# Reordering ScalarE's work per tile in a fused FFN, attention, FFN kernel, with a second transpose bank and an output projection summed in SBUF

### What is the reference?

```python
x = x + 0.5 * ffn(layernorm(x))
x = x + attn(layernorm(x))
x = x + 0.5 * ffn(layernorm(x))

# attn: 16 heads, 512 rows, two softmaxes of depth 64 per head
Q = einsum('bse,hec->bhsc', X, Wq) + bq;  K = ... Wk, bk;  V = einsum('bse,hed->bhsd', X, Wv) + bv
A1 = Q[..., :64] @ K[..., :64].T / 8
A2 = Q[..., 64:] @ K[..., 64:].T / 8
Pr = softmax(A1) - lam * softmax(A2)
Y = concat_heads(Pr @ V) @ Wo + bo
attn = layernorm(Y) * 0.2               # with gamma and beta
# ffn: sum over 8 experts of (silu(x @ Wg) * (x @ Wu)) @ Wd, width 512
```

### Which lines change?

In a step ScalarE now does the exponentials of the tile first, then the rounding of the projection, and then the copy. Before, it did the copy, the rounding, the exponentials. Even tiles are turned through psT, odd ones through psY, and a turn waits for the copy of the tile before last. The output projection of all pairs but the last two goes to psM, from where VectorE adds it into an SBUF tile (`turn_T`), six of them. The last two stay in psY, and VectorE adds the two sums at the end, where ScalarE made the copy before. The output projection of a pair is one step later, and each use of psM waits for the readers of the one before.

```diff
--- before.py
+++ after.py
@@ -158,8 +158,8 @@
         m.sem(n) for n in ("e1_scaled", "e2_dve", "e2_pool", "probs_dve", "probs_pool"))
     probs_T, copied_act, copied_dve = m.sem("probs_T"), m.sem("copied_act"), m.sem("copied_dve")
     pv_done, o_hi_done, o_lo_done, wo_done = m.sem("pv_done"), m.sem("o_hi_done"), m.sem("o_lo_done"), m.sem("wo_done")
-    y_T_done, y_turned, y_scaled, residual_done, x2_done = (
-        m.sem(n) for n in ("y_T_done", "y_turned", "y_scaled", "residual_done", "x2_done"))
+    y_added, y_T_done, y_turned, y_scaled, residual_done, x2_done = (
+        m.sem(n) for n in ("y_added", "y_T_done", "y_turned", "y_scaled", "residual_done", "x2_done"))
 
     NORMS = [("z", 0, 0), ("z", 0, 1), ("z", 1, 0), ("z", 1, 1), ("y", 0, 0), ("y", 0, 1), ("z", 2, 0), ("z", 2, 1)]
 
@@ -249,7 +249,7 @@
 
 
     WEIGH = [(13, 13), (15, 13), (17, 14), (19, 14)]
-    O_HIGH, O_LOW, O_PROJECT = (20, 15), (21, 16), (22, 17)
+    O_HIGH, O_LOW, O_PROJECT, Y_ADD = (20, 15), (21, 16), (23, 17), (24, 18)
 
     LAST = PAIRS - 1
     ORDER = [(h, qt) for h in range(2 * LAST) for qt in range(QT)] + [(2 * LAST + n, qt) for half in tiles for n in range(2) for qt in range(QT)[half]]
@@ -287,7 +287,7 @@
         if i >= SPARE_T:
             n, bank = divmod(i - SPARE_T, 2)
             return psA[n][:, bank].rearrange("p (k q) -> p k q", q=P)
-        return psT[:]
+        return (psT[:], psY[:].rearrange("p (k q) -> p k q", q=P))[i % 2]
 
     def half_due(i, lag):
         return HALF_AT.index(i - lag) if i - lag in HALF_AT else None
@@ -572,6 +572,20 @@
             dve.wait_ge(o_hi_done, g + 1)
             nc.vector.scalar_tensor_tensor(o_lo[:], psO[:], bv_s[:, g:g + 1], f32(o_hi[:]), ALU.add, ALU.subtract).then_inc(o_lo_done, 1)
 
+        def add_y(g):
+            dve.wait_ge(wo_done, g + 1)
+            if g == 0:
+                nc.vector.tensor_copy(turn_T[:], psM[:]).then_inc(y_added, 1)
+            else:
+                dve.wait_ge(y_added, g)
+                nc.vector.tensor_tensor(turn_T[:], psM[:], turn_T[:], ALU.add).then_inc(y_added, 1)
+
+        def last_y(half):
+            dve.wait_ge(wo_done, LAST + half + 1)
+            dve.wait_ge(y_added, LAST - 1)
+            nc.vector.scalar_tensor_tensor(turn_T[:, cols[half]], psY[:, cols[half]], bo_s[:], turn_T[:, cols[half]],
+                                           ALU.add, ALU.add).then_inc(y_T_done, 1)
+
         def low_last_o(half):
             dve.wait_ge(o_hi_done, LAST + half + 1)
             nc.vector.scalar_tensor_tensor(o_lo[:, cols[half]], psH[half], bv_s[:, LAST:LAST + 1], f32(o_hi[:, cols[half]]), ALU.add, ALU.subtract).then_inc(o_lo_done, 1)
@@ -608,6 +622,8 @@
                     maximum(i)
                 if i == 0:
                     low_m(FIRST[-1], FIRST_BANK[-1])
+                if (g := pair_due(i, Y_ADD)) is not None and g < LAST - 1:
+                    add_y(g)
                 if (past := slot_due(i, MIX)) is not None:
                     reciprocals(past)
                 past = SLOTS - 1 if i == SLOTS else slot_due(i, MIX_V)
@@ -633,8 +649,10 @@
                                            ALU.mult, ALU.add).then_inc(residual_done, 1)
             low_last_o(0)
             low_last_o(1)
+            last_y(0)
             dve.wait_ge(residual_done, 1)
             output_stats(0)
+            last_y(1)
             scale_output(0)
             output_stats(1)
             output(0)
@@ -757,26 +775,23 @@
             for i in range(ATTN_STEPS):
                 if i == COPY:
                     act.wait_ge(a_lo_done, len(A_PIECES))
-                for past in copied_at(i):
-                    if not copied_by_vector(past):
-                        copy_p(past)
+                if i < SLOTS:
+                    exps(i)
                 if i - M_READ in M_AT:
                     use = M_AT[i - M_READ]
                     if use[0] != "v":
                         high_m(use)
                     elif not on_vector(use):
                         copy_v(use)
-                if i < SLOTS:
-                    exps(i)
+                for past in copied_at(i):
+                    if not copied_by_vector(past):
+                        copy_p(past)
                 if (g := pair_due(i, O_HIGH)) is not None:
                     high_o(g)
                 if (half := half_due(i, LAST_O_HIGH)) is not None:
                     act.wait_ge(wo_done, LAST)
                     act.wait_ge(pv_done, LAST + half + 1)
                     nc.scalar.activation(o_hi[:, cols[half]], psH[half], ACT.Identity, bias=bv_s[:, LAST:LAST + 1]).then_inc(o_hi_done, 1)
-                if (half := half_due(i, LAST_Y)) is not None:
-                    act.wait_ge(wo_done, LAST + half + 1)
-                    nc.scalar.activation(turn_T[:, cols[half]], psY[:, cols[half]], ACT.Identity, bias=bo_s[:]).then_inc(y_T_done, 1)
             nc.scalar.activation(act_warm[:], ident[:, 0:1], ACT.Silu)
 
         act.wait_ge(ident_done, 3)
@@ -907,7 +922,7 @@
             if i >= SPARE_T:
                 pe.wait_ge(exp_done, 2 * (SLOTS - 1 + (i - SPARE_T) // 2))
             else:
-                wait_copied(i)
+                wait_copied(i - 1)
             pe.wait_ge(*mixed(i))
             for kt in range(J):
                 last = nc.tensor.matmul(bank_t(i)[:, kt], e1[:, i % E1, kt * P:(kt + 1) * P], ident[:], start=True, stop=True, is_transpose=True)
@@ -926,7 +941,7 @@
 
         def weigh_last(half):
             if half == 0:
-                pe.wait_ge(*read(M_ORDER[-1]))
+                pe.wait_ge(y_added, LAST - 1)
             else:
                 pe.wait_ge(o_lo_done, LAST)
             wait_copied(SLOTS - 2 * QT + 2 * HALF * (half + 1))
@@ -944,9 +959,18 @@
             three_pass(nc, psY[:, cols[half]], wo_hi[:, LAST], wo_lo[:, LAST], o_hi[:, cols[half]], o_lo[:, cols[half]],
                        False, True, same_group=half == 1).then_inc(wo_done, 1)
 
-        def project_o(g):
+        def wait_m_free(i):
+
+            pe.wait_ge(*read(M_ORDER[len(FIRST) + sum(n < i for n in M_AT) - 1]))
+            wait(pe, y_added, sum(pair_due(n, O_PROJECT) is not None for n in range(i)))
+
+        def project_o(g, i):
             pe.wait_ge(o_lo_done, g + 1)
-            three_pass(nc, psY[:], wo_hi[:, g], wo_lo[:, g], o_hi[:], o_lo[:], g == 0, g == PAIRS - 1).then_inc(wo_done, 1)
+            if g == LAST - 1:
+                wait_copied(SPARE_T)
+            else:
+                wait_m_free(i)
+            three_pass(nc, psY[:] if g == LAST - 1 else psM[:], wo_hi[:, g], wo_lo[:, g], o_hi[:], o_lo[:], True, g < LAST - 1).then_inc(wo_done, 1)
 
         def attention():
             pe.wait_ge(a_lo_done, len(A_PIECES))
@@ -961,13 +985,13 @@
                 for past in turned_at(i):
                     transpose_p(past)
                 if i in M_AT:
-                    pe.wait_ge(*read(M_ORDER[M_ORDER.index(M_AT[i]) - 1]))
+                    wait_m_free(i)
                     fill_m(M_AT[i])
                 for kt, lag in enumerate(WEIGH):
                     if (g := pair_due(i, lag)) is not None:
                         weigh_v(g, kt)
                 if (g := pair_due(i, O_PROJECT)) is not None:
-                    project_o(g)
+                    project_o(g, i)
                 if i in HALF_AT:
                     weigh_last(HALF_AT.index(i))
                 if (half := half_due(i, LAST_TURN)) is not None:
```

### Where does the old version spend its time?

One profiled execution on the slowest core, in us unless ns is written; L12 is line 12 of the kernel. 1 busy time (PEld: TensorE's weight loads), 2 busy tenths in 40 slices (PEclk: granted clock), 3 DMA queues, 4 the chain that ended last, 5 costly groups with the idle time before them and its releaser, 6 DMA issues.

```text
span 333.3 us, 5208 instructions; the slowest of 8 cores (332.0 to 333.3 us)
## 1 busy us (share of the span) xinstructions
PE 319.3 (96%) x1652; PEld 216.0 (65%) x1652; DVE 262.1 (79%) x496; ACT 259.1 (78%) x566; POOL 218.8 (66%) x203
## 2 busy tenths in 40 slices
PE   8999999999898999999999999999898999999996
PEld 8688788887455554555554555554467788888884
DVE  3876789886889898899988888988896676666663
ACT  2878888884689987999989899898854377777762
POOL 2535677993199796999998898879952135555510
PEclk9999999999999999999999999999999999999999
DMA  6486756430000030000300000000000003332000
GB/s 158 154 219 126 213 141 156 115 94 3 0 2 2 0 94 3 0 0 2 84 15 0 0 2 1 3 0 0 2 0 4 0 0 84 104 95 96 3 0 31
DMA packets 21532, 16.73 MB, mean 50 GB/s; under 512 B 3289, under 2 KB 17410, under 8 KB 21506
## 3 DMA queue, kind: packets, MB, share of 16 engines
q1 hardware_dynamic: 21506, 16.41, 18.5%
HBM read 16.14 MB, written 0.26 MB: 49 GB/s over the span
## 4 chain that ended last, share of the span: by engine, by line
PE 82%; DVE 11%; ACT 3%; POOL 1%; issue 1%; DVEq 0%; POOLq 0%; ACTq 0%
PE psA L896 13%; PE psA L35 9%; PE psO L922 8%; PE psA L36 8%; PE psA L39 8%; PE psT L913 8%; PE psY L35 5%; PE psY L39 5%; PE psY L36 5%; DVE neg_max L550 3%; PE psM L35 3%; PE psT L803 2%; DVE e L557 2%; PE psM L39 2%; PE psM L36 2%; DVE k_lo L540 1%
## 5 line engine op out<-in xcount | busy, mean ns | idle before, releaser
L550 DVE TENSOR_REDUCE neg_max<-psA 128x1 f32<-128x512 f32 x128 | 82.0, 682 | 10.5 <-PE psA L896 10.0
L739 ACT ACTIVATE e<-psA,neg_max 128x512 f32<-128x512 f32 x128 | 87.2, 695 | 3.1 <-DVE neg_max L550 2.5
L512 DVE TENSOR_TENSOR e<-psA,e 128x512 f32<-128x512 f32 x64 | 44.2, 691 | 36.1 <-ACT e L695 26.4
L430 POOL TENSOR_TENSOR e<-e 128x512 f32<-128x512 f32 x48 | 63.2, 1316 | 5.6
L695 ACT ACTIVATE e<-psA 128x512 f32<-128x512 f32 x64 | 38.3, 599 | 24.6 <-PE psA L39 22.7
L424 POOL TENSOR_SCALAR e<-e,recips 128x512 f32<-128x512 f32 x48 | 42.2, 879 | 18.6 <-DVE recips L554 18.5
L746 ACT ACTIVATE room<-psT 128x512 f32<-128x512 f32 x60 | 36.6, 610 | 9.2 <-PE psT L913 9.0
L402 POOL TENSOR_TENSOR wd_lo<-raw_d,wd_hi 128x512 fp32r<-128x512 f32 x15 | 20.9, 1394 | 31.9 <-ACT wd_hi L680 31.9
L913 PE MATMUL psT<-ident,e 128*128 128x128 f32 x240 | 39.3, 286 | 0.1
L913 PEld LDWEIGHTS psT<-ident,e 128*128 128x128 f32 x240 | 25.2, 140 | 21.9 <-issue 20.1
L402 POOL TENSOR_TENSOR wg_lo<-raw_g,wg_hi 128x512 fp32r<-128x512 f32 x15 | 21.9, 1460 | 20.7 <-ACT wg_hi L680 20.7
(11 more groups left out here) (178 smaller groups left out, 724.1 us busy)
## 6 DMA issues: line engine op xcount, KB each, us to landing
raw_g<-in_L_ffn_Wg_dram SPq DMA_DIRECT2D x16, 256.0 KB, 3.1
raw_u<-in_L_ffn_Wu_dram SPq DMA_DIRECT2D x16, 256.0 KB, 3.7
raw_d<-in_L_ffn_Wd_dram SPq DMA_DIRECT2D x16, 256.0 KB, 4.8
room<-in_L_attn_Wq_dram SPq DMA_DIRECT2D x4, 256.0 KB, 7.7
room<-in_L_attn_Wk_dram SPq DMA_DIRECT2D x4, 256.0 KB, 7.0
room<-in_L_attn_Wv_dram SPq DMA_DIRECT2D x2, 256.0 KB, 5.9
room<-in_L_attn_Wo_dram SPq DMA_DIRECT2D x2, 256.0 KB, 5.8
x_a<-in_L_attn_X_dram SPq DMA_DIRECT2D x2, 128.0 KB, 2.5
```

What stands on the lines that cost most here:

```text
L430: nc.gpsimd.tensor_tensor(e1[:, i % E1], e1[:, i % E1], e2[:, i % E2], ALU.add).then_inc(probs_pool, 1)
L512: nc.vector.tensor_tensor(hid[:, g % 2], psU[g % 2], gate[:, g % 2], ALU.mult).then_inc(hid_done, 1)
L550: nc.vector.tensor_reduce(neg_max[:, i % E1, n:n + 1], psA[i % 2][:, n], axis=AX_X, op=ALU.max, negate=True).then_inc(max_done, 1)
L739: nc.scalar.activation(e, psA[i % 2][:, n], ACT.Exp, bias=neg_max[:, i % E1, n:n + 1], accum_out=sums[:, i % E1, n:n + 1]).then_inc(exp_do ...
```

### What were the times without the change?

| what | value |
|---|---|
| time, median of 3 | 335.72 us (335.45 to 363.31) |
| profiled execution: its time, its span | 335.48 us, 333.3 us (cores 332.0 to 333.3) |
| TensorE matmuls busy | 319.3 us, 96% |
| VectorE busy | 262.1 us, 79% |
| ScalarE busy | 259.1 us, 78% |
| GpSimd busy | 218.8 us, 66% |
| granted TensorE clock | 1.000, one core 0.998 |
| chain that ended last | PE 82%, DVE 11%, ACT 3%, POOL 1%, issue 1% |

### Did it help?

Change in run time: +7.2%.

The changed kernel took 359.4 us (median of 4, 358.97 to 361.13) against 335.76 us. The ratio is 1.072, with a 95% interval of 1.067 to 1.076: 7% slower. Some executions of any kernel here are lengthened by a state of the chip (363.31 us among those of before); the ratios leave them out, so a ratio in this text need not be that of two medians.

The account below looks back on a forecast made before the run. The prediction took a chain of waits between ScalarE and VectorE in steps with a projection to bound the kernel. Its terms: 335.7 + 21 + 1 + 2 - 2 = 357.7 us; it predicted 357 us, range 344 to 368.

Parts of the forecast that it names:

- The step of the chain: Attention step with a projection: rounding behind exponentials makes the next maxima start 0.94 us later; 0.75 us net per projection.
- 28 projections at 0.75 us: Projections of q and k in attention: each was to cost 0.75 us net, 21 us for the 28.
- The eight projections of v in the first 16 steps: First 16 steps of attention: the eight v projections, which share the bank, were to add about 1 us.
- The six additions on VectorE: Output projection sums on VectorE: about 0.7 us each, at most 4 us, perhaps 2, as some fall into waits.
- 2 us taken off at the end and elsewhere: End and elsewhere: second turn bank and earlier exponentials free TensorE of short waits; 2 us less.
- The clock, which had no term: Whole kernel: the forecast sum had no clock term; engine busy times were read at the full granted clock.
- The other side: Attention: earlier exponentials release the scores' banks sooner, TensorE's waits vanish, about 330 us; faster by over 2% had chance 0.08.

### Why was the prediction right, and where its terms were off?

**The main cause.** In each step with a projection ScalarE now rounds the new projection of q or k behind the two exponentials instead of ahead of them. The exponentials need VectorE's maxima of that step; VectorE must take the projection's low part, which needs the rounding, before the next maxima. So maxima, exponentials, rounding, low part and next maxima stand in one chain across two engines that keep program order. It is shown from both sides: with the rounding alone put back ahead of the exponentials the changed kernel took 337.84 us instead of 359.4, and with the rounding alone put behind them the kernel before became 1.073 times as slow (1.061 to 1.084; the whole change 1.072). On core 7 that one move made the stretch from the first to the last maxima 20.2 us longer, the whole change 20.5. VectorE's wait for the rounding was 3.7 us before, 27.3 after, 30.9 in the kernel before with that one move; ScalarE's wait for the maxima rose from 1.6 to 32.2. The Trainium skill (TensorE: Matmul & The Clock Gate, "Architectural detail: the array is 16× 32×32, not 1× 128×128") says that the queues of ScalarE and VectorE are strictly first in, first out; the trace agrees: VectorE stood idle for 1.51 us ahead of a low part (164.15 to 165.66), although the next tile's scores were complete at 164.24.

**The step of the chain.** It was forecast by adding durations of the kernel before: the next maxima 0.94 us later in a step with a projection, a little given back in the step without one, 0.75 us net per projection. Measured on core 7 over tiles 17 to 53: 0.88 us later (2.81 to 3.69 us on average), 0.18 given back in the other steps (2.07 to 1.89), and 13.6 us more for 19 projections, 0.71 each. One step of the changed kernel taken by itself lasted 3.53 us, where the forecast durations add up to 3.69: the two exponentials took 1.34 us from their start to the rounding (163.60 to 164.94) instead of the forecast 1.45, and from the low part to the next maxima it was 0.67 instead of 0.73.

**28 projections at 0.75 us, forecast 21 us.** Measured: from the first to the last maxima 20.5 us more (154.59 to 175.08). The same change with ScalarE's old order took 155.59 us there, so the order's part is 19.5.

**The eight projections of v in the first 16 steps, forecast 1 us more.** This term was wrong: it is nothing. The eight steps in which they are read took 18.25 us before and 18.29 after. The first 17 steps grew by 6.0 us, all of it in the steps with a projection of q or k.

**The six additions on VectorE, forecast 2 us.** With the old order and all the rest of the change, the stretch from the first to the last maxima was 1.0 us longer (154.59 to 155.59). Six additions at 0.69 us are 4.1 us; VectorE's wait for scores fell there from 10.0 to 6.0 us, so most of them probably fell into time in which it waited anyway. The last addition comes behind the last maxima and is counted with the next term.

**2 us taken off at the end and elsewhere, for the second turn bank and earlier exponentials.** This term had the wrong sign. From the last maxima to the end the kernel took 1.5 us more (93.1 us instead of 91.6), and as much with the old order and the rest of the change. About 0.7 us of it arises at the last of the six additions, for which VectorE waits 1.10 us, and about 0.9 at the final sums. Timelines of core 7, before and then after:

```profile
252.50 0.48 ACT L779 ACTIVATE turn_T<-psY,bo_s 128x256 f32<-128x256 f32 x1
252.53 0.48 DVE L577 SCALAR_TENSOR_TENSOR o_lo<-psO,bv_s,o_hi 128x256 fp32r<-128x256 f32 x1 [1.24 <-ACT o_hi L776]
```

```profile
264.81 0.69 DVE L581 TENSOR_TENSOR turn_T<-psM,turn_T 128x512 f32<-128x512 f32 x1 [1.10 <-PE psM L39]
...
272.84 0.48 DVE L591 SCALAR_TENSOR_TENSOR o_lo<-psO,bv_s,o_hi 128x256 fp32r<-128x256 f32 x1 [1.24 <-ACT o_hi L794]
273.24 0.48 DVE L586 SCALAR_TENSOR_TENSOR turn_T<-psY,bo_s,turn_T 128x256 f32<-128x256 f32 x1
```

Before, ScalarE copied the first half of the output beside VectorE's low part; afterwards VectorE does one after the other, and its second half again behind the statistics. The second turn bank showed no gain: the changed kernel with ScalarE's old order took 337.83 us, with only the rounding put back and the copy last 337.84, and the kernel before, with neither the bank nor the additions, 335.88. No run has the bank without the additions, so its own effect stays open.

**The clock, which had no term.** The prediction took the granted clock as full. Core 7 kept it (mean 0.999) and grew by 21.1 us; the slowest cores of the changed kernel, with means of 0.986 and 0.985, ended at 357.2 us, which is 23.9 more than the slowest core before (333.3). So the forecast was off by 1.5 us too much for the order, 1 too much for v, 1 too much for the additions, 3.5 too little at the end and nearly 3 too little for the clock; another 0.9 us is an earlier start of the first maxima, which varied between 85.7 and 87.2 us over all the kernels here. The mechanism and its size were forecast; that the sum of 357 us lies as near to 359.4 as it does is in part luck, since these errors offset each other.

**The other side.** The prediction gave a chance to about 330 us, by earlier exponentials that free the scores' banks and spare TensorE short waits. It did not come: the exponentials need the maxima, which came later, and TensorE was busy for 36.03 us of 40 in the middle of attention instead of 39.06. There had been less than 1 us of 40 to gain.

### What carries over to other kernels?

When two engines hand each other work twice in a step, write down the order in which each meets the four items, and see whether the second exchange lies between the first and the next step's first. A move that gives no engine more work cost 7% here, because it placed one engine's hand-over behind a wait for the other. Do the work whose input is already there (the rounding) ahead of the work that waits (the exponentials), and price such a loop by adding the durations around it; the sum from the rows of the kernel before gave 0.75 us per projection, and 0.70 to 0.73 came of it, by whether the whole change or the order's part of it is counted (20.5 and 19.5 us for 28). The Trainium skill (Perfetto Trace Analysis, "Optimization Strategy") says to find the gaps on the engine one optimizes for and the semaphore that ended them; here the row with 1.51 us ahead of the low part named it at once.

### What did the hardware show that was not expected?

The clock fell on six of the eight cores, after a stretch with little work for TensorE that all eight had. Core 1 of the changed kernel, then core 7, in stretches of 2 us (PE, PEld, DVE, ACT, POOL busy, then the granted clock):

```profile
145.00:147.00 2.00, 1.40 (x9) 0.55 (x8) 2.00 (x5) 2.00 (x7) 2.00 (x3) 1.00 0.00 0
147.00:149.00 2.00, 0.61 (x6) 0.37 (x4) 1.96 (x4) 2.00 (x7) 1.92 (x3) 0.89 0.00 0
149.00:151.00 2.00, 1.94 (x6) 0.33 (x6) 1.98 (x6) 0.99 (x2) 1.25 (x1) 0.50 0.00 0
151.00:153.00 2.00, 2.00 (x10) 1.25 (x9) 1.04 (x3) 1.42 (x5) 1.85 (x2) 0.50 0.00 0
153.00:155.00 2.00, 2.00 (x9) 1.25 (x7) 1.67 (x4) 1.31 (x4) 1.86 (x2) 0.50 0.00 0
```

```profile
145.00:147.00 2.00, 1.40 (x9) 0.54 (x8) 2.00 (x5) 2.00 (x7) 2.00 (x3) 1.00 0.00 0
147.00:149.00 2.00, 0.62 (x6) 0.38 (x4) 1.96 (x4) 2.00 (x7) 1.92 (x3) 1.00 0.00 0
149.00:151.00 2.00, 1.95 (x11) 0.73 (x11) 1.97 (x5) 0.99 (x2) 1.26 (x1) 1.00 0.00 0
```

Both cores had TensorE busy for 0.6 of the 2 us from 147 to 149. Core 1 then went to half of the full clock, 1.2 instead of 2.4 GHz, and stayed there to 155 us; core 7 kept 2.4 GHz. Between 280 and 300 us core 1's clock was lower once more (a mean of 0.96), and core 7's was full. Core 1 ended 3.0 us later (357.2 against 354.2 us); that the clock is the reason is read from the granted clocks, not tested. The Trainium skill (TensorE: Matmul & The Clock Gate, "What's actually happening") says that the clock has these two levels and that the chip's look at activity runs freely, without regard to when a kernel starts; that two cores differ after nearly the same stretch agrees with that. In the profiled execution with the rounding put back ahead of the exponentials no core was under 0.998.
